# Decoder of two layers: scale rows spread two blocks ahead, small loads later in SyncE's queue

## The chip, the cores and the metric

One Trainium2 chip, all 8 cores. Each core computes one sample of a batch of 8 on its own; the weights are the same for all, and each core reads them from HBM for itself. The metric is the device time in microseconds (us) of the slowest core.

## The reference, cut to what matters

Per core the input is `x`, 128 tokens by 512. Six sublayers follow one another: self-attention with weights stored as 4-bit codes, a cross-attention, a mixture of low-rank experts, a narrow self-attention, a second cross-attention, and a linear layer with adapters. The change is in the first of them:

```python
def _dequant(codes, scales):
    w = codes.astype(jnp.float32) - 8.0
    return w * jnp.repeat(scales, GS, axis=0)      # GS = 128
...
q = hidden_states @ _dequant(q_codes, q_scales)    # 512 x 4096; k and v are 512 x 1024
...
attn = jax.nn.softmax(scores, axis=-1)             # causal
...
return out @ _dequant(o_codes, o_scales)           # 4096 x 512
```

So each 128 rows of a weight matrix share one row of scales, one scale for a column.

## The kernel before, in words

**Blocks.** All large weights are cut into blocks of 128 partitions by 2048 float32 (1 MB), each of four tiles of 128 x 512. `ORDER` lists them: 20 code blocks of the first layer (keys, values, queries and output weights; one block of queries and one of output weights for each of 8 steps, a step being one group of four heads), then those of the later layers. The first are number 0 (k), 1 (v), 2 (q of step 0), 3 (k), 4 (q of step 1), 5 (v), 6 (q of step 2), 7 (the output weights of step 0), and from there q and output weights in turn. Among the last ones stand 18 and 20, which already belong to the first cross-attention; 19 and 21 are the last two code blocks, 22 to 28 blocks of the cross-attention (23 its first q, 24 its second v, 28 its third q).

**Loading.** SyncE issues every DMA, in program order. `WeightStream.load` (L227 to L244) brings block n as two halves of 512 KB into one of five slots. It waits until block n - 5 is used (L235, a code block) or split (L238, L240, a later block). Small loads stand between the blocks: nine small tables (L583), the context (L585), small weights (L586), and at the end of the first layer two bias rows of the last sublayers and a list of starts, each spread over 128 partitions (L592). Ahead of these SyncE waits until all 80 code tiles are multiplied (L590), since the bias rows land where scale rows lay.

**Scales.** Tile kt of code block n has scale row 4n' + kt, n' being its number among the code blocks. A row has to stand on all 128 partitions. TensorE does this with a product of a one-hot column and the table of scales (L621), which fills a PSUM bank; from row 24 on every fourth row is instead spread by a DMA (L567). VectorE then turns codes to weights in place: (code - 8) * row (L1170), and counts `dequantized`. The first 24 or 28 rows have four banks, later ones two; a bank takes its next row only after the one in it has been multiplied (L619).

**How far ahead.** `rows_until(n)` says up to which row the rows are spread by the end of the product with block n. TensorE spreads them between the four products of the block (`broadcast_between`, L629), and VectorE multiplies the same range (`rows_during`, L1173) at fixed places between its other work: the rotation of queries (L1244, L1249), the maximum of the scores (L1291), the inverse sums (L1296), and near the end of the layer the low halves of the cross-attention's blocks (L275). The constant `BCAST_AHEAD = 3` makes it three blocks ahead; the first blocks have a list of their own, `EARLY_ROWS`. VectorE runs in order: if a code block has not landed, all that stands behind it waits, and TensorE with it at the next row whose bank is taken.

**Products.** A product of the first layer is a float32 matmul 128 x 512 (L175), four to a block. Between them stand transposes (L626), the causal mask added to the scores (L750), the scores (L768) and the product with the values (L790). In the cross-attention each float32 block is first split by ScalarE (high part, L257) and VectorE or GpSimd (low part, L275, L267), and multiplied in three passes (L159, L164). At the seam ScalarE splits block 24 before it writes the normed input xT (L953) for block 23.

## Time and profile before

| | us |
|---|---|
| median of 2 runs | 420.74 (418.04 to 423.43) |
| the profiled execution, own time | 420.18 |
| its span, core 7, the slowest | 418.6 |
| shortest span, core 5 | 407.4 |
| TensorE busy, share of the span | 377.3, 90% |
| VectorE busy | 293.2, 70% |
| ScalarE busy | 240.5, 57% |
| moved by DMA, mean rate | 90.49 MB, 216 GB/s |

The span runs from the first to the last instruction of one core; the own time is 1.6 us longer. Spans of the eight cores differ by 11.2 us. TensorE's row counts matmuls whose ends are modelled, so 90% is not 90% of its peak. The first layer ends on core 7 near 137 us.

### The profile page before, as it was taken

What the parts mean: (1) busy time and instruction counts of PE and PEld (TensorE: products, weight loads), DVE (VectorE), ACT (ScalarE), POOL (GpSimd) and SP (SyncE); (2) the same over time, 40 slices, a digit from 0 to 9 for tenths busy, and PEclk for the clock granted to TensorE, in tenths of its full rate; (3) what the DMA queues carried; (4) which work ended last, traced back from release to release, by engine and by line L of the source; (5) the groups of instructions that cost most, each with busy time, mean ns of one, the idle gap of its engine ahead of it and who ended that gap; (6) DMA issues with size and microseconds to landing.
All of it is one profiled execution on the core that took longest, in us unless ns stands there. A gap on an engine that the chain in (4) does not pass through costs nothing.

```text
span 418.6 us, 6376 instructions; the slowest of 8 cores (407.4 to 418.6 us)
## 1 busy us (share of the span) xinstructions
PE 377.3 (90%) x1681; PEld 269.6 (64%) x1681; DVE 293.2 (70%) x441; ACT 240.5 (57%) x541; POOL 117.0 (28%) x96
## 2 busy tenths in 40 slices
PE   2789979899999697999999998788899989999996
PEld 1345535455565576788887886666658766787864
DVE  1488555676475688989888878675786357888733
ACT  4011434434666467888778878337384367888630
POOL 0012110111321100220220145744720086674501
PEclk9999999999999888999999999679999899999999
DMA  6998588968778999998999954972337036881000
GB/s 162 259 293 264 155 269 253 317 229 232 234 221 180 300 344 332 306 326 210 310 331 352 351 205 113 326 279 79 121 81 277 2 119 214 269 254 52 0 2 25
DMA packets 28754, 90.49 MB, mean 216 GB/s; under 512 B 4352, under 2 KB 5120, under 8 KB 28720
## 3 DMA queue, kind: packets, MB, share of 16 engines
q1 hardware_dynamic: 28720, 90.09, 68.8%
q8 instruction: 15, 0.25, 0.2%
q14 instruction: 19, 0.16, 0.1%
HBM read 89.81 MB, written 0.26 MB: 215 GB/s over the span
## 4 chain that ended last, share of the span: by engine, by line
PE 62%; DMA 13%; DVE 10%; issue 6%; SPq 4%; ACT 3%; DVEq 0%; POOL 0%; ACTq 0%; POOLq 0%
DMA weights_raw<-weights_q 13%; PE proj_bank L159 12%; PE y_bank L159 7%; PE proj_bank L164 6%; PE y_bank L175 6%; PE proj_bank L175 4%; PE y_bank L164 4%; PE score_bank L768 4%; PE turn_bank L626 3%; PE outT_bank L790 3%; PE probsT_bank L626 3%; DVE weights_split L275 3%; ACT weights_split L257 2%; PE outT_bank L782 2%; PE outT_bank L787 1%
## 5 line engine op out<-in xcount | busy, mean ns | idle before, releaser
L267 POOL TENSOR_TENSOR weights_split<-weights_raw,weights_split 128x512 fp32r<-128x512 f32 x67 | 94.6, 1434 | 137.2 <-DVE masked_scores L1288 81.0
L257 ACT ACTIVATE weights_split<-weights_raw 128x1024 fp32r<-128x1024 f32 x114 | 116.1, 1053 | 26.0 <-PE y_bank L164 8.6
L275 DVE TENSOR_TENSOR weights_split<-weights_raw,weights_split 128x1024 fp32r<-128x1024 f32 (+1 forms) x89 | 116.3, 1345 | 10.6 <-ACT weights_split L257 8.8
L159 PE MATMUL proj_bank<-weights_split,xT 128*128 128x512 f32 x144 | 40.9, 430 | 4.3 <-ACT xT L953 3.1
L175 PE MATMUL y_bank<-weights_raw,v_step 128*128 128x512 f32 x88 | 44.2, 603 | 0.0
L159 PE MATMUL proj_bank<-weights_split,contextT 128*128 128x512 f32 x160 | 43.1, 409 | 1.0 <-DVE v_step L1382 1.0
L159 PE MATMUL y_bank<-weights_split,outT 128*128 128x512 f32 x144 | 37.1, 400 | 0.2 <-ACT outT L992 0.2
L159 PEld LDWEIGHTS proj_bank<-weights_split,contextT 128*128 128x128 f32 x160 | 30.2, 193 | 8.8 <-issue 2.3
L159 PEld LDWEIGHTS proj_bank<-weights_split,xT 128*128 128x128 f32 x144 | 27.9, 204 | 10.6 <-issue 5.3
L983 ACT ACTIVATE probs<-score_bank,neg_max 128x128 f32<-128x128 f32 x74 | 26.2, 367 | 14.0 <-DVE neg_max L1291 13.9
L1543 POOL TENSOR_TENSOR q_tok<-direct,crossed 128x512 f32<-128x512 f32 x9 | 11.7, 1305 | 72.8 <-DVE crossed L1249 72.4
L159 PEld LDWEIGHTS y_bank<-weights_split,outT 128*128 128x128 f32 x144 | 27.2, 191 | 7.2 <-issue 0.7
L175 PE MATMUL proj_bank<-weights_raw,v_step 128*128 128x512 f32 x64 | 31.5, 592 | 0.0
L621 PE MATMUL proj_bank<-scales,row_choice 128*128 128x512 f32 x26 | 17.7, 683 | 13.2 <-DVE scales L1407 8.3
L974 ACT ACTIVATE probsT<-probsT_bank 128x512 f32<-128x512 f32 (+1 forms) x24 | 13.8, 575 | 24.7 <-PE probsT_bank L626 24.7
L1291 DVE TENSOR_REDUCE neg_max<-score_bank 128x4 f32<-128x512 f32 (+1 forms) x19 | 12.8, 675 | 20.8 <-PE score_bank L768 19.4
L1170 DVE SCALAR_TENSOR_TENSOR weights_raw<-weights_raw,proj_bank 128x512 f32<-128x512 int32 x26 | 17.8, 684 | 12.3 <-DMA weights_raw<-weights_q 8.1
L1010 ACT ACTIVATE qT<-turn_bank 128x512 f32<-128x512 f32 x17 | 10.1, 595 | 23.1 <-PE turn_bank L626 23.1
L175 PEld LDWEIGHTS y_bank<-weights_raw,v_step 128*128 128x128 f32 x88 | 16.3, 193 | 10.1 <-issue 9.1
L626 PEld LDWEIGHTS probsT_bank<-ident,probs 128*128 128x128 f32 x104 | 12.2, 141 | 16.0 <-issue 15.1
L164 PE MATMUL proj_bank<-weights_split,contextT 128*128 128x512 f32 x80 | 22.2, 399 | 0.0
L164 PE MATMUL y_bank<-weights_split,outT 128*128 128x512 f32 x72 | 21.7, 424 | 0.0
(222 smaller groups left out, 651.0 us busy)
## 6 DMA issues: line engine op xcount, KB each, us to landing
weights_raw<-weights_q SPq DMA_DIRECT2D x50, 512.0 KB, 8.4
weights_raw<-weights_o SPq DMA_DIRECT2D x50, 512.0 KB, 7.4
weights_raw<-weights_k SPq DMA_DIRECT2D x24, 512.0 KB, 10.1
weights_raw<-weights_v SPq DMA_DIRECT2D x24, 512.0 KB, 9.3
head_mask<-in_position_bias SPq DMA_DIRECT2D x8, 256.0 KB, 8.9
head_mask<-in_scales SPq DMA_DIRECT2D x6, 256.0 KB, 6.6
kT_step<-in_scales SPq DMA_DIRECT2D x4, 256.0 KB, 8.7
weights_raw<-weights_moe_a SPq DMA_DIRECT2D x2, 512.0 KB, 7.1
```

The lines of the kernel that those rows point to most:

```text
L159: pe.matmul(out, stationary(HI, kt), moving(part, kt), start=first and kt == 0 and part == HI, stop=False, skip_group_check=True)
L164: done = pe.matmul(out, stationary(LO, kt), moving(HI, kt), start=False, stop=last and kt == KT - 1, skip_group_check=True)
L175: done = pe.matmul(out, stationary(kt), moving(kt), start=first and kt == 0, stop=last and kt == KT - 1, skip_group_check=True)
L257: act.activation(self.split_tiles(n, HI, half * h, half * (h + 1)), self.raw_tiles(n, half * h, half * (h + 1)), ACT.Copy).then_inc(self.h ...
L267: pool.tensor_tensor(self.split_tiles(n, LO, t, t + 1), self.raw_tiles(n, t, t + 1), as_f32(self.split_tiles(n, HI, t, t + 1)), ALU.subtra ...
L275: dve.tensor_tensor(self.split_tiles(n, LO, a, z), self.raw_tiles(n, a, z), as_f32(self.split_tiles(n, HI, a, z)), ALU.subtract).then_inc( ...
L621: pe.matmul(bcast_bank(r), row_choice[:, row:row + 1].broadcast_to([128, 128]), scales[:, r // SCALE_ROWS, :], start=True, stop=True).then ...
L626: last = pe.transpose(bank[:, h * 128:(h + 1) * 128], tok[:, h * 128:(h + 1) * 128], ident[:])
L768: last = pe.matmul(bank[:, h * 128:(h + 1) * 128], qT[:, h, :], keys, start=not masks, stop=True, skip_group_check=True)
L974: act.activation(probsT[:, cols_of(heads)], turned_probs(layer, s, part)[0][:, cols_of(heads)], ACT.Copy)\
L983: last = act.activation(probs_slot(layer, s)[:, h * S:(h + 1) * S], src[:, h * S:(h + 1) * S], ACT.Exp, bias=neg_max[:, slot(layer, s), h: ...
L1170: dve.scalar_tensor_tensor(raw, raw.bitcast(I32), 8.0, row, ALU.subtract, ALU.mult)\
```

## The change

`EARLY_ROWS` goes. `rows_until(n)` now counts the code blocks up to n + 2 for every n, so it yields 8, 12, 16, 20, 24, 28 for n = -1 to 4 where it yielded 9, 13, 19, 24, 28, 32. `BCAST_AHEAD` stays 3 for what the later layers split. In SyncE's program the tables are issued after block 9 (before: 7), the context after block 11 (before: 10), the small weights after block 13 (before: with the context). Nothing else changes; the number of instructions of every kind stays the same.

```diff
-EARLY_ROWS = [9, 13, 19, 6 * KT]
-SPREAD_BY_DMA = [r for r in range(EARLY_ROWS[-1], KT * len(CODE_NUMBER)) if r % KT == 2]
+ROWS_AHEAD = 2
+SPREAD_BY_DMA = [r for r in range(6 * KT, KT * len(CODE_NUMBER)) if r % KT == 2]
...
 def rows_until(n):
-    if n + 1 < len(EARLY_ROWS):
-        return EARLY_ROWS[n + 1]
-    return KT * len([m for m in CODE_NUMBER if m <= n + BCAST_AHEAD])
+    return KT * len([m for m in CODE_NUMBER if m <= n + ROWS_AHEAD])
...
             sp.dma_start(scales_raw[:, 1, :], a["scales0"][1]).then_inc(scales_loaded[1], 16)
-            load(RAW_SLOTS + 3)
+            load(2 * RAW_SLOTS)
             for to, name in tables:
                 sp.dma_start(to[:], a[name]).then_inc(tables_loaded, 16)
-            load(2 * RAW_SLOTS + 1)
+            load(2 * RAW_SLOTS + 2)
             sp.dma_start(masked_scores[:], a["contextT"]).then_inc(context_loaded, 16)
+            load(3 * RAW_SLOTS - 1)
             sp.dma_start(small_raw[:], a["small"]).then_inc(small_loaded, 16)
```

Line numbers of the changed kernel are lower by one or two. **Place 1, TensorE, around the product with block 0** (`y_bank<-weights_raw`; L621, now L620, are rows of scales being spread). Before, from row 8 on:

```order
L621 MATMUL proj_bank<-scales,row_choice 128x512
L621 MATMUL turn_bank<-scales,row_choice 128x512
L175 MATMUL y_bank<-weights_raw,v_step 128x512
L621 MATMUL outT_bank<-scales,row_choice 128x512
L175 MATMUL y_bank<-weights_raw,v_step 128x512
L621 MATMUL probsT_bank<-scales,row_choice 128x512
L175 MATMUL y_bank<-weights_raw,v_step 128x512
L621 MATMUL proj_bank<-scales,row_choice 128x512
L175 MATMUL y_bank<-weights_raw,v_step 128x512
L621 MATMUL turn_bank<-scales,row_choice 128x512
```

Now, from row 8 on:

```order
L620 MATMUL proj_bank<-scales,row_choice 128x512
L173 MATMUL y_bank<-weights_raw,v_step 128x512
L620 MATMUL turn_bank<-scales,row_choice 128x512
L173 MATMUL y_bank<-weights_raw,v_step 128x512
L620 MATMUL outT_bank<-scales,row_choice 128x512
L173 MATMUL y_bank<-weights_raw,v_step 128x512
L620 MATMUL probsT_bank<-scales,row_choice 128x512
L173 MATMUL y_bank<-weights_raw,v_step 128x512
L620 MATMUL proj_bank<-scales,row_choice 128x512
```

Before, the row ahead of block 0's last product is row 12, into the bank of row 8; now it is row 11, into the bank of row 7, and row 12 stands behind that product.

**Place 2, SyncE, from block 7 on** (`weights_o` x2 is a code block of output weights in two halves, `weights_q` of queries; `bias_o<-in_scales` and `bias_ffn<-in_scales` are scale rows spread by DMA). Before:

```order
L244 DMA weights_raw<-weights_o 128x1024 x2
L583 DMA ln_weight<-in_ln_weight 128x4
L583 DMA mask_bytes<-in_mask 128x128
L583 DMA cos<-in_cos 128x32
L583 DMA sin<-in_sin 128x32
L583 DMA kv_rows<-in_kv_rows 128x8
L583 DMA bias_q<-in_bias_q 128x32
L583 DMA bias_k<-in_bias_k 128x8
L583 DMA up_w<-in_ffn_up 48x512
L583 DMA batch_number<-in_batch_number 128x1
L567 DMA bias_o<-in_scales 128x512
L244 DMA weights_raw<-weights_q 128x1024 x2
```

Now:

```order
L242 DMA weights_raw<-weights_o 128x1024 x2
L565 DMA bias_o<-in_scales 128x512
L242 DMA weights_raw<-weights_q 128x1024 x2
L565 DMA bias_ffn<-in_scales 128x512
L242 DMA weights_raw<-weights_o 128x1024 x2
L581 DMA ln_weight<-in_ln_weight 128x4
L581 DMA mask_bytes<-in_mask 128x128
L581 DMA cos<-in_cos 128x32
L581 DMA sin<-in_sin 128x32
L581 DMA kv_rows<-in_kv_rows 128x8
L581 DMA bias_q<-in_bias_q 128x32
L581 DMA bias_k<-in_bias_k 128x8
```

The nine tables stood ahead of block 8; now blocks 8 and 9 stand ahead of them, and block 10 behind.

**Place 3, TensorE, the product with block 19** (`y_bank<-weights_raw`, the last code block but one; the `weights_split,contextT` rows are block 18 ahead of it). Before:

```order
L768 MATMUL score_bank<-kT_all,qT 128x128 x4
L621 MATMUL turn_bank<-scales,row_choice 128x512
L159 MATMUL proj_bank<-weights_split,contextT 128x512 x2
L621 MATMUL proj_bank<-scales,row_choice 128x512
L159 MATMUL proj_bank<-weights_split,contextT 128x512 x4
L621 MATMUL turn_bank<-scales,row_choice 128x512
L159 MATMUL proj_bank<-weights_split,contextT 128x512 x2
L164 MATMUL proj_bank<-weights_split,contextT 128x512 x4
L175 MATMUL y_bank<-weights_raw,v_step 128x512 x2
L626 MATMUL probsT_bank<-ident,probs 128x128 x4
L175 MATMUL y_bank<-weights_raw,v_step 128x512 x2
L790 MATMUL outT_bank<-probsT,v_all 128x512
```

Now:

```order
L767 MATMUL score_bank<-kT_all,qT 128x128 x4
L157 MATMUL proj_bank<-weights_split,contextT 128x512 x8
L162 MATMUL proj_bank<-weights_split,contextT 128x512 x4
L620 MATMUL turn_bank<-scales,row_choice 128x512
L173 MATMUL y_bank<-weights_raw,v_step 128x512
L620 MATMUL proj_bank<-scales,row_choice 128x512
L173 MATMUL y_bank<-weights_raw,v_step 128x512
L625 MATMUL probsT_bank<-ident,probs 128x128 x4
L173 MATMUL y_bank<-weights_raw,v_step 128x512
L620 MATMUL turn_bank<-scales,row_choice 128x512
L173 MATMUL y_bank<-weights_raw,v_step 128x512
L789 MATMUL outT_bank<-probsT,v_all 128x512
```

The last three rows that TensorE spreads stood between the products of block 18; now they stand between those of block 19, the last one ahead of its last product. VectorE multiplies the layer's last tiles, rows 76 to 79, behind them.

## Rows read from the trace of the kernel before

**Rows 1.** The chain that ended last, in order of time: start us, us, what
```profile
79.97 0.86 PE proj_bank L175 x2
80.83 0.23 PE proj_bank L621
...
140.74 14.58 DMA weights_raw<-weights_q
```

**Rows 2.** Busy time by stretch; columns are named in the first row
```profile
core 7: us, PE busy (x) PEld busy (x) DVE busy (x) ACT busy (x) POOL busy (x), PEclk, DMA share, GB/s
8.00:38.00 30.00, 26.46 (x70) 13.71 (x71) 20.66 (x35) 4.29 (x10) 3.49 (x6) 1.00 0.95 276
38.00:80.00 42.00, 37.32 (x142) 20.63 (x140) 23.95 (x44) 15.92 (x49) 5.06 (x4) 1.00 0.81 250
80.00:110.00 30.00, 30.00 (x106) 16.47 (x105) 21.07 (x39) 12.94 (x44) 3.82 (x3) 1.00 0.71 207
...
137.00:155.00 18.00, 14.32 (x58) 10.95 (x57) 14.71 (x23) 10.64 (x15) 1.06 (x2) 0.81 1.01 327
```

**Rows 3.** Spans of two of the cores
```profile
core 3: 414.3 us, clock 0.969
...
core 7: 418.6 us, clock 0.967
```

**Rows 4.** Waits from 10 to 80 us: us in total, times, longest us
```profile
DVE weights_raw L1170 <- DMA weights_raw<-weights_q: 10.6, 6, 3.0
...
PE proj_bank L621 <- DVE weights_raw L1170: 4.9, 5, 1.8
DVE weights_raw L1170 <- DMA weights_raw<-weights_o: 4.9, 3, 2.8
```

**Rows 5.** TensorE, core 7: start us, us, engine line op tiles xcount [idle before]
```profile
21.19 0.47 PE L621 MATMUL proj_bank<-scales,row_choice 128*128 128x512 f32 x1 [1.78 <-DVE weights_raw L1170]
...
26.82 0.47 PE L621 MATMUL turn_bank<-scales,row_choice 128*128 128x512 f32 x1 [0.71 <-DVE weights_raw L1170]
...
38.09 0.47 PE L750 MATMUL score_bank<-causal,identR 128*128 128x512 f32 x1
...
89.16 0.79 PE L750 MATMUL score_bank<-causal,identR 128*128 128x512 f32 x1
...
100.27 0.79 PE L750 MATMUL score_bank<-causal,identR 128*128 128x512 f32 x1
```

**Rows 6.** TensorE, core 3, the mask product of steps 0, 1 and 4
```profile
35.39 0.47 PE L750 MATMUL score_bank<-causal,identR 128*128 128x512 f32 x1
...
47.47 0.80 PE L750 MATMUL score_bank<-causal,identR 128*128 128x512 f32 x1
...
81.69 0.80 PE L750 MATMUL score_bank<-causal,identR 128*128 128x512 f32 x1
```

**Rows 7.** DMA issues: count, KB each, median us from issue to landing
```profile
weights_raw<-weights_q SPq DMA_DIRECT2D x50, 512.0 KB, 8.4
```

**Rows 8.** SyncE's DMA queue, core 7, around the small tables
```profile
34.70 0.76 SPq L583 DMA_DIRECT2D ln_weight<-in_ln_weight  x1
...
40.33 0.42 SPq L583 DMA_DIRECT2D batch_number<-in_batch_number  x1
...
42.12 0.85 SPq L244 DMA_DIRECT2D weights_raw<-weights_q  x2
```

**Rows 9.** VectorE, core 7: the last two scaled tiles of the layer
```profile
126.16 0.68 DVE L1170 SCALAR_TENSOR_TENSOR weights_raw<-weights_raw,turn_bank 128x512 f32<-128x512 int32 x1
```

**Rows 10.** SyncE's DMA queue, core 7, at the end of the layer
```profile
126.92 0.33 SPq L592 DMA_DIRECT2D bias_o<-in_bias_o  x1
...
130.25 0.80 SPq L244 DMA_DIRECT2D weights_raw<-weights_v  x2
```

**Rows 11.** ScalarE, core 7, at the norm between the layers
```profile
140.41 1.06 ACT L257 ACTIVATE weights_split<-weights_raw 128x1024 fp32r<-128x1024 f32 x1 [4.91 <-DMA weights_raw<-weights_v]
...
143.33 0.61 ACT L953 ACTIVATE xT<-turn_bank,ln_weight 128x128 fp32r<-128x128 f32 x2
```

## The prediction

> **What bounds the kernel now.** First the spans of the cores: they differ, and the slowest alone counts; I follow core 7 (418.6) and core 3 (414.3) [rows 3]. Next the busy time by stretch [rows 2]. From 8 to 38 us the DMA share is 0.95 at 276 GB/s. From 38 to 80 us TensorE is busy for 37.3 of 42 us, so it stalls. From 80 to 110 us it is busy all the time and DMA for 0.71. From 137 to 155 us, after the layer, DMA is busy all the time at 327 GB/s and TensorE is not. The chain of waits tells what stands behind each stretch [rows 1]: between 80 and 110 us it goes through TensorE, with 0.86 us for a product and 0.23 us for a spread row; at 140.74 it goes for 14.6 us through one DMA, the first half of block 28. So the first layer is stalled by loads until about 80 us, then bound by TensorE, and the seam to the cross-attention is bound by what DMA still has to bring.
>
> What the stalls are stands in the waits from 10 to 80 us [rows 4]: VectorE waits 10.6 and 4.9 us for code blocks that have not landed, and TensorE 4.9 us for VectorE at a spread row. The loop: VectorE wants block n + 3 while TensorE multiplies with block n; block n + 3 was issued when block n - 2 was done. Its lead is one block.
>
> **Term 1, the lead: steps 0 to 4.** A step without a stall takes 100.27 - 89.16 = 11.11 us from one mask product to the next [rows 5]; step 0, which has more in it, took 47.47 - 35.39 = 12.08 on core 3 [rows 6], and I take that as its length without a stall. The four steps from 0 to 4 would so take 12.08 + 3 x 11.11 = 45.4 us. Core 7 took 89.16 - 38.09 = 51.1: 5.7 us of stalls. Core 3 took 81.69 - 35.39 = 46.3: 0.9 us.
> Half a step is 5.6 us. Issue to want is one block now, 5.6 us, and two blocks then, 11.1 us; a half block takes 8.4 us from issue to landing in the median [rows 7]. That lies between the two, so I take all of these stalls away. The bank and VectorE limits stay as in the unstalled steps, whose order within a step doesn't change, so nothing new comes late there. Bounds: nothing gained, if landings grow with the earlier demand, and all.
> One rule of the Trainium skill speaks against this term. "DMA: Bandwidth & Descriptors", section "Anatomy of one DMA", fits a DMA (on the GpSimd path) with about 2.0 us plus bytes over 436 GB/s; for 512 KB that is an estimate of 3.2 us. By it a lead of 5.6 us would do, and term 1 would be nought. The median here, with eight cores loading, is 8.4 us [rows 7], and the row decides.
>
> **Term 2, the first blocks.** The one-row shift at place 1: before, the last product of block 0 stands behind row 12, which waits until row 8 is multiplied, that is for block 2's landing (1.78 us of wait at 21.19 [rows 5]). Now it goes ahead of that wait: 0.86 + 0.23 = 1.1 us. The product with block 1 carries four spread rows, not six: 2 x 0.23 = 0.5. Its wait at 26.82 (0.71 us, more with the one behind it) came from the rotation of the keys standing on VectorE ahead of rows 13 to 15; now rows 8 to 11 are all that its four spread rows need, and they are ahead of the rotation: about 1.0. Sum 2.6 us, an estimate, for core 7, and I take it for core 3 too. Bounds: 0.5 (DMA is busy for 0.95 of the stretch [rows 2], so a later landing could eat it) and 3.5.
>
> **Term 3, what comes back.** At a given step one block's rows less are spread, three by TensorE. They come later in the layer: 3 x 0.23 = 0.7 us returns (it was counted in terms 1 and 2). No bound below; above 1.
>
> **Term 4, the small loads.** The tables take SyncE 40.33 + 0.42 - 34.70 = 6.1 us to issue, and block 8, whose slot came free in this time, is issued at 42.12 [rows 8]. That delay is part of the stalls of term 1. In their new place they delay block 10, whose slot comes free about 4 us after they begin, by 1 to 3 us out of a lead of 11.1. 11.1 - 2.5 = 8.6 against 8.4 us to landing: I take 0, bound above 1.5. VectorE wants the tables only after step 4, ScalarE the context after step 5; both are more than 20 us off. Price 0.
>
> **Term 5, SyncE's wait at the end of the layer.** The step that the change doesn't mention. SyncE waits until all 80 tiles are multiplied, then issues bias rows, starts and a position bias, and only then block 24. Now the last tile is multiplied at 126.16 + 0.68 = 126.84 us [rows 9], the bias rows go at 126.92, and block 24 at 130.25, when block 19 is used [rows 10]: the wait is hidden behind block 19's product. Then (place 3) the last spread row stands 0.86 + 0.23 = 1.1 us ahead of that product's end, and VectorE still has the low halves of a block and two tiles of 0.7 us to do behind it; the last tile is ready about 0.7 us after block 19 is used, at 130.9 on this clock. The bias rows start 4.0 us later, and block 24 behind them at about 133.5 on core 7, 3.2 us late. Queued behind are blocks 25 to 28. ScalarE waits for block 24 already (4.91 us at 140.41) and stands in front of xT at 143.33 with it [rows 11]; the chain then runs through block 28 at a full DMA [rows 1, 2]. I take 3 us. Bounds: 0, if DMA makes good the time, as it moves the same bytes and the share over the whole first layer leaves room; 5, if all 4.0 us and a slower landing of the rows count. The stretch has no row like it, so both ends stay.
>
> **Sum.** Core 7: -5.7 - 2.6 + 0.7 + 3 = -4.6, 414.0. Core 3: -0.9 - 2.6 + 0.7 + 3 = +0.2, 414.5. Core 3 becomes the slowest at 414.5. Later stretches shift as they are, since a slot is issued by what the engines have used. The own time is 420.18 - 418.6 = 1.6 us over the span: 416.1. The profiled execution lies 0.56 us under the median of 420.74, so I say 416.5.
>
> **Rivals.**
> *The seam costs nothing* (term 5 is 0). For: the DMA has free time before it. Against: ScalarE waits for block 24 already. Core 7 411.0, core 3 411.5: 413.1.
> *Bandwidth, not lead, is the bound until 80 us.* For: 276 GB/s at a share of 0.95 before 38 us. Against: 250 GB/s at 0.81 after it, below the 327 of the seam [rows 2]. A full DMA then gives only what one block less in advance is worth, 1 MB and a quarter for its row, 1.31 MB / 327 GB/s = 4.0 us, in place of 8.3 - 0.7. Core 7: 418.6 - 4.0 + 3 = 417.6, so 419.2. The Trainium skill has a rule on this side, "HBM Reference", that both cores of a pair streaming get about 358 GB/s each; the 327 GB/s of the seam lies near it, the 250 does not.
> *Slower: the seam outweighs the gain.* Place: block 24, then xT, then block 23's product. The bias rows and block 24 land 4.0 + 3.2 = 7.2 us late, as delays of issue and of landing add up behind a full queue, and TensorE, idle for longer, falls to the lower of its clock levels for more of the stretch: the granted clock is 0.81 over 18 us [rows 2], 3.4 us of it lost now; half as much again is 1.7. Core 3: 414.3 - 2.8 + 7.2 + 1.7 = 420.4, and 422.0. It decides as soon as the seam's price passes a core's own gain, 2.8 us on core 3.
> *The stalls are not the loads'* and stay, so term 1 is nought: core 7 419.7, 421.3. The trace names the loads [rows 4], so 0.02 of chance; the page's fit under term 1 would lead here.
> *The change doesn't do what it says* has no room: the order of instructions shows it.
>
> **How the numbers follow.** Forecast 0.45, its own range 412 to 420; seam free 0.22; bandwidth 0.18; slower 0.12; stalls that stay 0.02; the rest 0.01. A change of under 2% is about what a measurement of this kernel can't tell from none: 412.3 to 429.2. Faster by more: less than half of the free seam and the low end of the forecast, 0.18. Slower by more: 0.03. Between: 0.79. The range goes from 409, the free seam with a quieter slowest core, to 424, the slower rival with the 2.7 us by which the runs shown differ from their median.
>
> **What would show it.** In the changed profile: block 0's last product ahead of 20 us; steps of 11.1 us from step 1 on; no wait of TensorE at a spread row after 40 us; the layer ending at about 132 us on core 7 and 129.5 on core 3; the bias rows issued behind the use of block 19 and block 24 about 2.5 to 3.2 us after it; ScalarE's wait for block 24 longer than 4.9. I am wrong if steps 1 to 3 still take 13 us (bandwidth), if the seam from the layer's end to step 1 of the cross-attention is no longer than before (seam free), or if later stretches don't simply shift.

## The result and the profile after

| | before | after |
|---|---|---|
| median, us | 420.95 (19 runs) | 416.26 (20 runs) |
| the profiled execution, own time | 420.18 | 414.46 |
| its span, core 7 | 418.6 | 412.9 |
| its span, core 3 | 414.3 | 408.4 |
| mean of the eight spans | 411.9 | 410.2 |

The ratio is 0.990, 95% interval 0.9875 to 0.9925: 1% faster, about 4.2 us, inside what the forecast called no change to be told. The forecast was 416.5. How much of that nearness is earned is the question below, since the terms under it were not all right.

The busy time of core 7 by stretch, changed kernel, columns as in [rows 2]:

```profile
core 7: us, PE busy (x) PEld busy (x) DVE busy (x) ACT busy (x) POOL busy (x), PEclk, DMA share, GB/s
8.00:38.00 30.00, 28.71 (x86) 16.11 (x87) 22.25 (x39) 6.82 (x22) 4.75 (x7) 1.00 0.97 274
38.00:80.00 42.00, 42.00 (x161) 24.22 (x161) 28.73 (x49) 17.96 (x55) 5.11 (x4) 1.00 0.98 266
80.00:110.00 30.00, 30.00 (x106) 16.49 (x105) 20.78 (x38) 15.60 (x47) 6.33 (x5) 1.00 0.94 276
137.00:155.00 18.00, 13.73 (x68) 10.47 (x66) 16.42 (x20) 12.93 (x22) 1.29 (x1) 0.97 1.00 308
```

TensorE is now busy for all of 38 to 80 us, where it lacked 4.7 us [rows 2], and DMA's share there is 0.98, not 0.81. The waits of core 7 from 10 to 80 us in which VectorE waits for a block, or TensorE for VectorE or GpSimd, are two (us in total, times, longest):

```profile
DVE weights_raw L1169 <- DMA weights_raw<-weights_q: 1.8, 1, 1.8
PE turn_bank L625 <- POOL k_tok L1542: 0.2, 1, 0.2
```

Against 10.6, 4.9 and 4.9 us [rows 4]. TensorE on core 7, then core 3, at the mask products:

```profile
32.73 0.47 PE L749 MATMUL score_bank<-causal,identR 128*128 128x512 f32 x1
...
44.80 0.80 PE L749 MATMUL score_bank<-causal,identR 128*128 128x512 f32 x1
56.09 0.80 PE L749 MATMUL score_bank<-causal,identR 128*128 128x512 f32 x1
...
78.31 0.80 PE L749 MATMUL score_bank<-causal,identR 128*128 128x512 f32 x1
```

```profile
32.47 0.47 PE L749 MATMUL score_bank<-causal,identR 128*128 128x512 f32 x1
44.55 0.80 PE L749 MATMUL score_bank<-causal,identR 128*128 128x512 f32 x1
```

Steps 0 to 4 take 78.31 - 32.73 = 45.6 us on core 7, where they took 51.1; core 3 is now the same. The loads of core 7 land later, though, than the 8.4 us of [rows 7] (count, KB, median us):

```profile
weights_raw<-weights_q SPq DMA_DIRECT2D x50, 512.0 KB, 9.6
weights_raw<-weights_o SPq DMA_DIRECT2D x50, 512.0 KB, 8.3
```

9.6 us of a lead of 11.1, by this median. It is taken over the whole program, though: of the half blocks issued from 20 to 75 us, the median is 10.7 us on core 7 and 11.2 on core 2, and neither stalls in the steps. So the lead of 11.1 is a rough figure, and the margin can't be read off it. Now the seam: SyncE's queue, TensorE and ScalarE, all core 7.

```profile
120.59 0.33 SPq L591 DMA_DIRECT2D bias_o<-in_bias_o  x1
...
121.91 0.43 SPq L596 DMA_DIRECT2D head_mask<-in_position_bias  x1
122.43 1.38 SPq L242 DMA_DIRECT2D weights_raw<-weights_v  x2
```

```profile
119.01 1.02 PE L173 MATMUL y_bank<-weights_raw,v_step 128*128 128x512 f32 x2
...
129.99 0.38 PE L649 MATMUL turn_bank<-ident,centered 128*128 128x128 f32 x2
...
134.21 3.47 PE L157 MATMUL proj_bank<-weights_split,xT 128*128 128x512 f32 x8 [3.18 <-ACT xT L952]
...
143.21 0.40 PE L749 MATMUL score_bank<-pad_add,identR 128*128 128x512 f32 x1
```

```profile
131.23 1.06 ACT L255 ACTIVATE weights_split<-weights_raw 128x1024 fp32r<-128x1024 f32 x1 [5.86 <-DMA weights_raw<-weights_v]
132.50 1.06 ACT L255 ACTIVATE weights_split<-weights_raw 128x1024 fp32r<-128x1024 f32 x1 [0.21 <-DMA weights_raw<-weights_v]
133.46 0.61 ACT L952 ACTIVATE xT<-turn_bank,ln_weight 128x128 fp32r<-128x128 f32 x2
```

The product of block 19 ends at 120.0, the bias rows go 0.6 us later, block 24 2.4 us later than that product's end. ScalarE waits 5.86 us for it.

For all that follows, the way of a core is cut into four: the start up to the mask product of step 0; steps 0 to 4; from there to the first transposes of the norm, the layer's end; the seam, from those to the first mask product of the cross-attention (143.21 - 129.99 = 13.2 above); and the rest of the span. Each number is the mean over the eight cores of one profiled execution, read from the rows of TensorE; the last column is the mean of the eight spans.

| | mask of step 0 | steps 0 to 4 | to layer's end | seam | rest | span |
|---|---|---|---|---|---|---|
| before | 35.6 | 48.3 | 50.8 | 11.6 | 265.5 | 411.9 |
| after | 33.3 | 45.6 | 51.7 | 12.8 | 266.8 | 410.2 |

One execution is not all. Runs in which one die was slower at a lower clock, or which lay over 1.5% above the fastest, are left out of the means and ratios here. Over the 18 comparable runs that are left of the changed kernel the mean of the spans is 410.4 and the slowest core 414.2; over 82 such runs of the kernel before, of all comparisons together, 413.4 and 418.8. So a core gains 3.0 us and the slowest one 4.6: part of the gain of the slowest is that the cores lie closer together (3.8 us from mean to slowest, 5.4 before).

How much a column means is told by kernels that share its code. Seven of the kernels profiled for this document, the changed one and six of the experiments, have its first layer as it is. Their mask product of step 0 comes at 33.3 to 34.9 us (mean of the cores; 34.1 over the seven), and their steps take 45.6 or 45.7 us every time. The 33.3 of the table is the earliest of the seven. The three with the old first rows have it at 35.6 to 36.5. So the start gained about 2 us, and a difference of 1.5 us there between two profiles shows nothing. Behind the seam, eight kernels with the same code show a rest of 265.2 to 266.8 us. At the seam the changed code shows 12.8 to 13.2 in four kernels, the old code 11.6 and 12.4 in two.

### The profile page after: what moved, and what is told of

It reads as the page before. It is cut to its first block, busy times and chain, and to the rows that moved or that the text cites. A ratio compares the mean times of both kernels' runs of the same rounds, so it can differ in the third digit from the quotient of the medians.

```text
span 412.9 us, 6376 instructions; the slowest of 8 cores (407.6 to 412.9 us)
## 1 busy us (share of the span) xinstructions
PE 370.5 (90%) x1681; PEld 267.1 (65%) x1681; DVE 293.8 (71%) x441; ACT 240.3 (58%) x541; POOL 116.8 (28%) x96
## 4 chain that ended last, share of the span: by engine, by line
PE 63%; DVE 13%; DMA 10%; issue 6%; ACT 3%; SPq 1%; POOL 1%; DVEq 1%; ACTq 0%; POOLq 0%
PE proj_bank L157 9%; PE y_bank L173 8%; PE proj_bank L173 7%; PE y_bank L157 6%; PE score_bank L767 4%; PE proj_bank L162 4%; DMA weights_raw<-weights_o 4%; PE y_bank L162 4%; DVE weights_split L273 4%; PE turn_bank L625 4%; DMA weights_raw<-weights_k 3%; PE outT_bank L789 3%; PE probsT_bank L625 3%; DMA weights_raw<-weights_q 3%; PE outT_bank L781 2%
## 5 line engine op out<-in xcount | busy, mean ns | idle before, releaser
L157 PE MATMUL proj_bank<-weights_split,contextT 128*128 128x512 f32 x160 | 42.1, 404 | 2.0 <-DVE v_step L1381 1.4
L157 PE MATMUL proj_bank<-weights_split,xT 128*128 128x512 f32 x144 | 37.5, 402 | 2.6 <-ACT xT L952 1.4
L157 PEld LDWEIGHTS proj_bank<-weights_split,contextT 128*128 128x128 f32 x160 | 29.1, 188 | 10.4 <-issue 4.5
L982 ACT ACTIVATE probs<-score_bank,neg_max 128x128 f32<-128x128 f32 x74 | 26.2, 368 | 14.0 <-DVE neg_max L1290 13.9
L157 PEld LDWEIGHTS proj_bank<-weights_split,xT 128*128 128x128 f32 x144 | 25.7, 188 | 8.2 <-issue 3.6
L973 ACT ACTIVATE probsT<-probsT_bank 128x512 f32<-128x512 f32 (+1 forms) x24 | 13.8, 576 | 24.2 <-PE probsT_bank L625 24.2
L1290 DVE TENSOR_REDUCE neg_max<-score_bank 128x4 f32<-128x512 f32 (+1 forms) x19 | 12.8, 675 | 21.1 <-PE score_bank L767 19.5
L620 PE MATMUL proj_bank<-scales,row_choice 128*128 128x512 f32 x27 | 19.0, 705 | 8.4 <-DVE scales L1406 8.4
L625 PE MATMUL probsT_bank<-ident,probs 128*128 128x128 f32 x104 | 16.6, 281 | 6.3 <-DVE probs L1306 5.9
L162 PE MATMUL proj_bank<-weights_split,contextT 128*128 128x512 f32 x80 | 22.2, 399 | 0.0
## 6 DMA issues: line engine op xcount, KB each, us to landing
weights_raw<-weights_q SPq DMA_DIRECT2D x50, 512.0 KB, 10.4
head_mask<-in_scales SPq DMA_DIRECT2D x6, 256.0 KB, 11.3
```

Source lines behind the costliest of these rows:

```text
L157: pe.matmul(out, stationary(HI, kt), moving(part, kt), start=first and kt == 0 and part == HI, stop=False, skip_group_check=True)
L162: done = pe.matmul(out, stationary(LO, kt), moving(HI, kt), start=False, stop=last and kt == KT - 1, skip_group_check=True)
L620: pe.matmul(bcast_bank(r), row_choice[:, row:row + 1].broadcast_to([128, 128]), scales[:, r // SCALE_ROWS, :], start=True, stop=True).then ...
L625: last = pe.transpose(bank[:, h * 128:(h + 1) * 128], tok[:, h * 128:(h + 1) * 128], ident[:])
L973: act.activation(probsT[:, cols_of(heads)], turned_probs(layer, s, part)[0][:, cols_of(heads)], ACT.Copy)\
L982: last = act.activation(probs_slot(layer, s)[:, h * S:(h + 1) * S], src[:, h * S:(h + 1) * S], ACT.Exp, bias=neg_max[:, slot(layer, s), h: ...
```

## The experiments

**The two halves of the change.** First the rows two ahead with the small loads in their old places; then the kernel before with only the small loads moved.

```diff
 # rows only: against the changed kernel
-            load(2 * RAW_SLOTS)
+            load(RAW_SLOTS + 3)
...
-            load(2 * RAW_SLOTS + 2)
+            load(2 * RAW_SLOTS + 1)
...
-            load(3 * RAW_SLOTS - 1)
```

> The changed kernel with its small loads back in their old places: only the rows are spread two blocks ahead. Theory L (the lead of the loads is what mattered): the tables delay block 8 by about 3 us out of a lead of 11, so the steps of the first layer still take 11.1 us and the time is 416 to 417.5. Rival T (it was the tables, issued ahead of block 8, that stalled the layer): the steps from 1 to 3 stall again and the time is 419 to 421.

Measured: 417.49 us, ratio 0.992 (0.989 to 0.995). Steps 0 to 4 sum to 46.8 us, mask product of step 0 at 34.2. The time is just as theory L says, but its steps of 11.1 us are not there: four of the eight cores still stall, core 3 for 3.3 us in all. The rows alone bring 1.5 of the 2.7 us that the steps gained; the tables in their old place cost the other 1.2. The start lies within the scatter given above.

```diff
 # loads only: against the kernel before
-            load(RAW_SLOTS + 3)
+            load(2 * RAW_SLOTS)
...
-            load(2 * RAW_SLOTS + 1)
+            load(2 * RAW_SLOTS + 2)
...
+            load(3 * RAW_SLOTS - 1)
```

> The kernel before with only the small loads moved; rows stay three blocks ahead. Theory L: block 8 comes earlier, but blocks 9 to 12 still land with a lead of one block, so steps 1 to 3 keep stalls of 1 to 3 us each on slow cores; 419 to 421. Rival T: the stalls go with the tables and the time is 416 to 417.

Measured: 418.98 us, ratio 0.993 (0.990 to 0.997), between the two theories. The steps fall to 47.1 us, half way: moving 6 us of issuing out of SyncE's way frees 1.3 us of the steps, about what it costs when put back with the lead at two blocks. In the steps the halves add up, 1.5 and 1.3 of 2.7 us, and neither is enough alone. In time, 0.992 and 0.993 are not told apart, nor is either from the 0.990 of both, so which half is worth more stays open.

**The lead taken back.** The changed kernel, but each code block from 5 on is issued one block later.

```diff
-                    sp.wait_ge(self.used, old + 1)
+                    sp.wait_ge(self.used, old + 1 + (n in CODE_NUMBER))
```

> The changed kernel, whose code blocks from number 5 on are issued one block later (when block n - 4 is used, not n - 5). Rows stay two blocks ahead, so the lead from issue to want is one block again, as in the kernel before, while the order of the instructions is the changed one. Theory L (the lead): steps 1 to 3 stall again, by 2 us and more in the mean of the cores, and the time is 419 to 424. Rival O (the order, with fewer rows in flight, is what freed the steps): steps stay at 12.1, 11.3, 11.1 and 11.1 us and the time at 416 to 417.

Measured: 420.32 us, ratio 1.000 (0.996 to 1.003): the whole gain is gone. The places are not those expected. The steps take 46.5 us, 0.9 more than in the changed kernel, where 2 and more were forecast; the seam is 14.5, 1.7 longer; the mask product of step 0, at 34.8, lies within the scatter of the unchanged start. One reason why the steps lose so little can be read: the half blocks issued from 20 to 75 us land 7.1 us after issue in the median of all cores, in the changed kernel 9.5. What is issued later lands faster, so lead and landing time move together. The waits of its slowest core from 10 to 80 us show that the loop is back, but smaller than in [rows 4]:

```profile
DVE weights_raw L1169 <- DMA weights_raw<-weights_q: 7.0, 3, 3.5
...
PE proj_bank L620 <- DVE weights_raw L1169: 4.5, 4, 2.4
```

So the order of instructions alone doesn't give the gain, and rival O falls. That later issues cost the whole gain is shown; that they cost it in the steps is shown for 0.9 us only, and more of it goes at the seam.

**The first blocks.** The changed kernel with the list of the kernel before for the first rows.

```diff
+EARLY_ROWS = [9, 13, 19, 6 * KT]
...
+    if n + 1 < len(EARLY_ROWS):
+        return EARLY_ROWS[n + 1]
```

> The changed kernel with the old list for the first blocks (9, 13, 19, 24 rows), two blocks ahead from block 3 on. Theory of term 2: block 0's last product waits for block 2 again, the mask product of step 0 comes 2 to 2.6 us later on every core, and the time is 418 to 419. Rival (DMA makes good the time, or the lead takes it up): the mask product of step 0 comes under 1 us later, 416 to 417.

Measured: 419.59 us, ratio 0.994 (0.991 to 0.998). The mask product of step 0 comes at 36.5, 3.2 us later, and 2.4 later than the mean of the seven; the steps behind it stay without a stall, and the layer ends 3.2 later. The waits that it brings back stand on TensorE at spread rows, here on core 0:

```profile
21.48 0.47 PE L623 MATMUL proj_bank<-scales,row_choice 128*128 128x512 f32 x1 [1.49 <-DVE weights_raw L1172]
26.78 0.47 PE L623 MATMUL turn_bank<-scales,row_choice 128*128 128x512 f32 x1 [0.48 <-DVE weights_raw L1172]
```

They are the two of [rows 5], at the same rows.

**Still fewer rows ahead.** The changed kernel with one block ahead up to block 14.

```diff
-    return KT * len([m for m in CODE_NUMBER if m <= n + ROWS_AHEAD])
+    return KT * len([m for m in CODE_NUMBER if m <= n + (1 if n < 15 else ROWS_AHEAD)])
```

> The changed kernel, with the scale rows one block ahead of the products for the blocks up to 14, and two from there. If the lead is what counts and two blocks are enough, as my theory has it, nothing is left to gain in the steps (11.1 us each already): only the first blocks can gain, up to 1.5 us at the mask product of step 0, or lose as much, where TensorE waits for VectorE's rows at the banks; time 415 to 417.5. Rival: with one block the chain from a spread row through VectorE to the product gets too short, every block waits for its tiles: steps of 12 us and over, time 420 or more.

Measured: 416.60 us, ratio 0.992 (0.989 to 0.995). The mask product of step 0 comes at 30.4, 2.9 us earlier, twice what was allowed; but the stretch from step 4 to the layer's end takes 54.4 us, 2.7 more, and the layer ends where it did (130.7). Step 0 takes 12.3 us, the others 11.3, 11.1 and 11.1: one block ahead is enough for VectorE in the steps, and the rival falls there. The 2.7 us all go in one step, 13.9 us in place of 11.1, where the lookahead grows to two blocks. There TensorE waits for VectorE at two spread rows, here on core 7:

```profile
97.19 0.47 PE L620 MATMUL proj_bank<-scales,row_choice 128*128 128x512 f32 x1 [1.05 <-DVE weights_raw L1169]
99.16 0.47 PE L620 MATMUL proj_bank<-scales,row_choice 128*128 128x512 f32 x1 [0.41 <-DVE weights_raw L1169]
```

So 1.5 us are a new wait, and the rest is not broken down here, but the spread rows that come later are in it: what the start gains is in part only shifted.

**The seam.** The changed kernel, but the bias rows and the starts are sent in step 3 of the cross-attention, and block 24 waits for nothing but its slot.

```diff
-                if s == 1:
-                    sp.wait_ge(stream.dequantized, KT * len(CODE_NUMBER))
-                    for to, name in rows:
-                        sp.dma_start(to[:], a[name].partition_broadcast(128)).then_inc(rows_loaded, 16)
...
+                if s == 3:
+                    for to, name in rows:
+                        sp.dma_start(to[:], a[name].partition_broadcast(128)).then_inc(rows_loaded, 16)
```

> The changed kernel, with the bias rows and starts issued in step 3 of the cross-attention, behind block 30, and with no wait for all 80 tiles ahead of block 24. Theory S (term 5, the seam costs 3 us): block 24 is issued within 0.2 us of block 19's last product in place of 2.5 us behind it, xT comes earlier, and the time is 412.5 to 414.5. Rival F (the seam was free): 415.5 to 417, as the changed kernel.

Measured: 416.54 us, ratio 0.990 (0.987 to 0.994). The seam takes 9.6 us on every core, 3.2 less than in the changed kernel. This is not yet the price of term 5: the edit takes away the wait and also the three spreads ahead of block 24, which the kernel before had too. The time doesn't fall, as rival F says, since the rest takes 270.8, 3.9 more. The next runs ask why.

**ScalarE at the seam.** The changed kernel, but ScalarE splits block 24 behind xT.

```diff
-                                high(task)
+                                high(task, hold=2 * (layer == SELFATT and task == (CROSS0, "v", 0)))
...
+            high((CROSS0, "v", 0))
```

> The changed kernel with ScalarE splitting block 24 behind the normed input xT, not ahead of it. Theory X (block 24 in front of xT is the path of the seam): xT is ready about 0.6 us after the norm's transposes, the seam from there to the first mask product of the cross-attention shrinks from 12.8 to under 11 us, and the time is 414 to 415.5. Rival D (the seam is bound by what DMA brings, blocks 24 to 28): the first product starts earlier, the mask product doesn't, and the time stays at 416 to 417.

Measured: 417.09 us, ratio 0.992 (0.989 to 0.996), seam 14.0. xT no longer stands behind block 24: the first product of the cross-attention starts 1.25 us after the norm's transposes on every core, where it was 3.7 in the mean. The seam is not shorter. TensorE now waits for the queries q_tok instead, 3.2 us in the mean (1.5 in the changed kernel), and ScalarE is late with them as it waits for a block of keys that it splits first; core 0:

```profile
139.37 1.06 ACT L255 ACTIVATE weights_split<-weights_raw 128x1024 fp32r<-128x1024 f32 x1 [2.56 <-DMA weights_raw<-weights_k]
```

```profile
142.39 1.09 PE L625 MATMUL turn_bank<-ident,q_tok 128*128 128x128 f32 x4 [3.83 <-ACT q_tok L966]
```

So the wait in front of xT was there, as said, but taking it away only uncovers the next one: on this core the landing of the blocks behind block 24 sets when the seam ends, as rival D says.

**The rows later still.** The bias rows in the last step of the cross-attention, with the choice of the adapter, which reads the starts, moved behind it; and the same with ScalarE's split behind xT.

```diff
-                if s == 3:
+                if s == STEPS - 1:
                     for to, name in rows:
                         sp.dma_start(to[:], a[name].partition_broadcast(128)).then_inc(rows_loaded, 16)
```

> The changed kernel with the bias rows and starts issued in step 7 of the cross-attention, where DMA is not full, and the choice of the adapter, which reads the starts, in the second cross-attention. Theory G (in the experiment that put them in step 3 the seam gave 3.2 us and the full DMA there took 4 us back): the seam is 9.6 us again, the rest as in the changed kernel, 266 to 267, and the time is 412.5 to 414. Rival R (what the seam gives comes back later whatever stands there, as the cross-attention is bound by DMA as a whole): the seam is 9.6, the rest 269 to 271, and the time 416.

> Both of the last two edits. Theory X with G: 411.5 to 413.5. If block 24 lands early without the bias rows ahead of it, its split no longer holds up xT, and the time is that of the bias rows moved alone, within 0.5 us.

Measured: 423.35 us, ratio 1.007 (1.004 to 1.010), and 422.77, 1.006 (1.002 to 1.009). Seam 10.4 and 10.3, rest 276.0 and 274.9. Both theories miss: in this place the rest takes 9.2 and 8.1 us more than in the changed kernel. On core 7 of the first of the two the first row is issued at 208.84 us and lands at 219.7, the second lands at 222.4; the busy time by stretch:

```profile
210.00:216.00 6.00, 6.00 (x30) 4.90 (x29) 5.36 (x9) 5.16 (x11) 1.13 (x1) 1.00 0.84 256
216.00:222.00 6.00, 6.00 (x40) 5.34 (x39) 4.95 (x5) 3.72 (x6) 0.00 (x0) 1.00 0.69 76
222.00:230.00 8.00, 6.00 (x28) 4.56 (x27) 1.99 (x4) 2.25 (x3) 2.35 (x2) 1.00 0.96 296
```

From 216 to 222 us DMA's engines are busy for 0.69 of the time and move 76 GB/s. Few bytes at a high share: not the number of bytes but the way in which they are read seems to cost. Two questions follow, whether it is the spreads at all, and what in them.

**The spreads taken away.** The bias rows go into partition 0 alone, first in the changed kernel, then in the one with the rows last. Both kernels leave out the biases of the last two sublayers on the other 127 partitions.

```diff
-                        sp.dma_start(to[:], a[name].partition_broadcast(128)).then_inc(rows_loaded, 16)
+                        one = to[:] if name == "starts" else to[0:1]
+                        from_row = a[name].partition_broadcast(128 if name == "starts" else 1)
+                        sp.dma_start(one, from_row).then_inc(rows_loaded, 16)
```

> The changed kernel; the two bias rows are loaded into partition 0 alone (2 KB each in place of 256 KB written), at the same place and behind the same wait; the list of starts is spread as before. Left out: the biases of the last two sublayers on the other 127 partitions. It asks what the spreads themselves cost at the seam. Theory A, the wait for 80 tiles is what costs there, the rows' transfer is small beside it: the seam stays near 12.8 us (the mean over the cores, from the last transposes of the norm to the first mask product of the cross-attention) and the time within 1 us of the changed kernel's 416.3. Theory B, the writes of the spread rows hold up block 24 behind them: the seam falls by 1.5 us or more, the time to 413.5 to 415.

Measured: 416.74 us, ratio 0.993 (0.988 to 0.997); seam 11.4, rest 267.2. The seam falls by 1.4 us, the time does not, so neither theory holds whole: of the 3.2 us above 9.6 at the seam, about 1.4 are the spreads of the two bias rows and 1.8 the wait, the issuing and the starts.

> The kernel with the bias rows last (423.35 us; the rest of the program behind the seam 276.0 us where the changed kernel has 266.8), with the same edit: the bias rows go into partition 0 alone, the starts are spread as before, and the choice of the adapter stays in the later place that it has in that kernel. Left out: the biases on 127 partitions. Theory A, the spreads of the rows are what costs 9 us there: the rest falls to 269 us or less, the time to 413 to 417. Theory B, it is the later choice of the adapter or the starts, or another order of work that comes of it: the rest stays at 274 or more, the time at 421 to 424. In between, both.

Measured: 418.17 us, ratio 0.997 (0.993 to 1.001). The rest is taken from the mean span of the comparable runs, 412.3, less the 141.3 us to the seam's end: 271.0. By the same sum the kernel with whole spreads has 416.9 - 141.9 = 275.0 and the changed one 410.4 - 143.4 = 267.0. Of 8 us, 4 are the two spreads; the other 4 are the starts, which still come late, and the later choice of the adapter, and these two were not told apart.

**The same bytes from copies.** The kernel with the rows late, but each bias row stands 128 times in HBM, and each partition reads its own copy.

```diff
-                        sp.dma_start(to[:], a[name].partition_broadcast(128)).then_inc(rows_loaded, 16)
+                        from_rows = a[name].partition_broadcast(128) if name == "starts" else a[name]
+                        sp.dma_start(to[:], from_rows).then_inc(rows_loaded, 16)
...
+        "bias_o": c(np.broadcast_to(t["L1_xattn_bo"], (128, D))),
```

> The kernel with the bias rows late (416.54 us; seam 9.6 us, rest 270.8), with the rows read from 128 copies of each that stand one behind another in HBM, in place of one row read 128 times: the same bytes written, and each partition reads its own. Theory A, reading one row of 2 KB 128 times by eight cores is what is slow: the rows land in 5 us or less after issue (9.4 and 8.7 before), the rest falls to 268 us or less and the time to 412 to 415. Theory B, it is the place in a full DMA that costs, whatever they are read from: rest 270 to 271.5, time 415.5 to 417.5.

Measured: 414.40 us (5 runs), ratio 0.989 (0.983 to 0.995); the rest falls from 270.8 to 267.3, mean of the spans of the profiled execution 409.7. The landings are shorter, 6.7 and 6.9 us in the mean of the cores, where one row read 128 times took 7.5 and 8.1. They did not fall to 5, but the rest did as theory A says. Core 0, on which the effect is among the largest, by stretch, first with one row, then with copies (the rows are issued at 145.5 us in the first, at 147.6 in the second):

```profile
145.00:150.00 5.00, 4.35 (x19) 3.19 (x17) 4.90 (x6) 4.87 (x12) 1.30 (x1) 1.00 0.95 195
150.00:155.00 5.00, 2.16 (x17) 1.98 (x18) 4.35 (x7) 2.55 (x5) 0.00 (x0) 1.00 1.01 229
155.00:160.00 5.00, 5.00 (x30) 4.24 (x29) 3.20 (x4) 1.14 (x2) 1.28 (x1) 1.00 0.97 156
```

```profile
145.00:150.00 5.00, 5.00 (x30) 4.30 (x29) 4.90 (x6) 3.42 (x4) 1.30 (x1) 1.00 1.02 362
150.00:155.00 5.00, 2.42 (x12) 1.75 (x11) 4.79 (x8) 4.07 (x12) 0.00 (x0) 0.89 0.89 280
155.00:160.00 5.00, 5.00 (x22) 4.55 (x22) 3.19 (x4) 4.00 (x5) 0.00 (x0) 0.50 0.95 279
```

The engines are as busy in both, the rate is 156 to 229 GB/s in one and 279 to 362 in the other. Over all cores, in the 15 us from the issue of the rows, it is 251 GB/s with one row and 299 with copies, at shares of 0.96 and 0.97. The DMA packets themselves show where the time goes. In the 18 us from the issue there are 384 of 2 KB on core 0 in both kernels (the two rows and a position bias, 128 each), and they take 198 ns each with one row, 95 with copies; the mean over the cores is 150 ns (91 to 232) and 92 (84 to 103). Number and size of the packets are the same, only the addresses that they read differ. And ScalarE on core 0 of the first has this wait, for the block queued behind the rows:

```profile
163.49 1.06 ACT L255 ACTIVATE weights_split<-weights_raw 128x1024 fp32r<-128x1024 f32 x1 [7.35 <-DMA weights_raw<-weights_v]
```

With copies, ScalarE's waits for DMA there are 1.1 us at the longest. In time, the ratios with copies (0.983 to 0.995), with the rows late from one row (0.987 to 0.994) and of the changed kernel (0.9875 to 0.9925) are not told apart by these runs; that each beats the kernel before is shown.

## Why the prediction came out as it did

The time is 0.2 us from the forecast, but not every step is right; misses of opposite sign stand in the sum.

| us | core 7 forecast | core 7 | core 3 forecast | core 3 |
|---|---|---|---|---|
| term 1, steps 0 to 4 | -5.7 | -5.5 | -0.9 | -0.7 |
| term 2, to the mask of step 0 | -2.6 | -5.4 | -2.6 | -2.9 |
| term 3, step 4 to layer's end | +0.7 | +0.9 | +0.7 | +0.9 |
| term 5, seam | +3 | -0.6 | +3 | -0.4 |
| the rest | 0 | +4.7 | 0 | -2.8 |
| span | 414.0 | 412.9 | 414.5 | 408.4 |

*Term 1, the lead: right in place and size, the cause in two parts.* All eight cores run the steps without a stall. But the rows two ahead bring only 1.5 us of the 2.7 in the mean, and the small loads the rest; the prediction counted the tables' delay as part of these stalls and gave them no share. The Trainium skill's rule that was weighed against the term ("DMA: Bandwidth & Descriptors", "Anatomy of one DMA"), an estimate of 3.2 us for half a block, fares no better after than before: the landings are 9.6 us here. What the term did not see is that landings move with the lead: 8.4 us before and 9.6 after in the medians of core 7, and 7.1 where the lead was taken back.

*Term 2, the first blocks: mechanism and size right in the mean, too small on core 7.* It was sized 2.6 us with 3.5 as its upper bound. Core 3 gained 2.9 and the mean of the cores 2.4, or 1.9 between the means of the three old starts and the seven new ones; the run with the old list gives 2.4 to 3.2. Core 7 gained 5.4, beyond the bound: it had the latest start of the eight cores before (38.1 us, the others 34.7 to 36.8), and its waits were counted from that one execution. Why it was so late there is open.

*Term 3: 0.7 forecast, 0.9 measured.* The run with one block ahead shows that such a return can be larger than the rows: 2.7 us, of which 1.5 are TensorE's waits for VectorE.

*Term 4, the small loads: price 0, as forecast.* No wait in the steps comes of them in the new place, though block 10 is issued 3.6 us after its slot came free on core 7 (47.66 us against 44.1), more than the 1 to 3 that were allowed. The run with rows only shows what the old place was worth, 1.2 us of the steps.

*Term 5, the seam: the step that failed, in its size.* The sequence is as forecast: rows 0.6 us behind block 19's use (0.7), block 24 at 2.4 (2.5 to 3.2), ScalarE's wait over 4.9 on core 7 (5.86; the slowest core beside it, core 4, shows 3.27). Forecast were 3 us. The seam went from 13.8 to 13.2 on core 7 and from 14.0 to 13.6 on core 3; the mean rose by 1.2, from 11.6 to 12.8. Block 24 is issued 2.3 us later against block 19's product than before, yet on both cores its second half lands 2.4 or 2.5 us behind the norm's transposes in either kernel: DMA made the time good there, which was the term's lower bound. The bias rows landed faster too, the first 4.4 us after issue on core 7 where it took 7.3. These two cores already had the longest seams, 4 us over the 9.6 that cores 0 and 5 of the kernel before show, and that all eight show when the rows come late; the other six paid. So the forecast added a price to a path that had been just as late before. Its path, ScalarE ahead of xT, is only the first of two waits, and the second ends the seam as late without it, as the split behind the norm shows.

*Later stretches shift as they are: not borne out on a single core, not refuted in the mean.* The rest took 4.7 us more on core 7 and 2.8 less on core 3, 1.3 more in the mean. The mean of 266.8 is the highest of eight kernels with the same code there (265.2 and up), so the 1.3 can be one execution's scatter; single cores of these eight lie between 263.1 and 270.6. What makes them differ is open.

*Who is slowest.* The forecast had core 3 at 414.5; it came out at 408.4, and the slowest were cores 4 and 7 at 412.9, core 4 by a rest of 270.0. Which core is slowest changes from run to run, so following one core by its own numbers gave the right time in part by luck. On core 7 term 2 lacked 2.8 us of gain and term 5 had 3.6 of loss too many; 4.7 in the rest took most of that back. The profiled execution took 414.46 us where 416.1 was forecast for it, and it lies 1.8 us under the median of its kernel, not the 0.56 that was assumed (416.1 and 0.56 give 416.7, not 416.5). Over the comparable runs the slowest core is at 414.2.

*The rivals.* Seam free, 413.1: the prediction named a seam no longer than before as a sign that it was wrong, and on core 7 and 3, the cores that it followed, this sign came; in the mean it did not. Bandwidth, 419.2: falls, steps of 11.1 us at 266 GB/s. But DMA's share is now 0.98 from 38 to 80 us and 0.94 behind it, so more of the same may meet it. Slower, 422.0, and stalls that stay, 421.3: fall.

## What to carry to other kernels

How far ahead an engine in strict order consumes is taken from how far ahead the loads are: with a fixed number of slots, one block less of lookahead on VectorE is one block more of lead for DMA. In the steps it cost nothing here, down to one block; growing it again later did. Landing times are no constants to hold a lead against, since they grew with it. Where the two are near, look at every core, not at two, and before a difference between two profiles is given a cause, see how far profiles with the same code in that stretch differ. A small load's price is not its bytes: put it where the queue behind it has slack, and take it away in an experiment before believing that a wait in front of it is what costs.

## What the runs showed of the hardware

A row of 2 KB that all eight cores read 128 times each slows down the transfers around it. On core 0, 156 to 229 GB/s at a DMA share of 0.95 to 1.01, where the same bytes from 128 copies let 279 to 362 GB/s through; at another place, 76 GB/s at 0.69 on core 7. The landings of such rows were 7.5 and 8.1 us in the mean of the cores, from copies 6.7 and 6.9. As a packet of 2 KB took 150 ns in the mean with one row and 92 with copies, at the same number and size, the cause is which addresses are read. What it is in reading one address again and again that takes the time, the eight cores together or one core alone, is not shown.

The scale rows that DMA spreads in the first layer are read in the same way, and their packets are slow too. From 65 to 105 us of the changed kernel, where six in seven packets of 2 KB are of scale rows, they take 149 to 206 ns each by core; from 165 to 195 us, where they are of the position bias and each row is read once, 85 to 98 ns, beside a DMA as full (0.98 on core 7). The rows take 11.0 and 12.3 us from issue to landing on core 7. What reading them from copies would save was not tried.

```profile
bias_o<-in_scales SPq DMA_DIRECT2D x3, 256.0 KB, 11.0
bias_ffn<-in_scales SPq DMA_DIRECT2D x3, 256.0 KB, 12.3
```
